# Six edits in a five-stage transformer kernel: fold banks, early clearing, grouped powers, destinations ahead, hand-loaded tables, and reciprocal roots by logarithm and exponential

## The chip, the cores and the metric

One core of one Trainium2 chip. The metric is the device time of one execution in microseconds; the median of several runs stands for a kernel.

## The reference

The input is 16 batches of 512 samples in 250 columns. What is computed, cut to what matters here:

```python
h = alpha * (dct(x)[:64] @ W + b)              # 250 tokens of 256 numbers a batch
h = h + attn0(layernorm(h))                    # 16 heads of 64, rotary, causal softmax
h = h + ffn0(layernorm(h))                     # 8 experts, the best one a token, gelu
h = h + attn1(layernorm(h))                    # scores * decay ** distance, one head of 256
h = h + ffn1(layernorm(h))                     # 32 experts, four a token, silu, plus a shared expert

def layernorm(x): return (x - mean(x)) / sqrt(var(x) + 1e-5)

def attn1(x):
    q, k, v = x @ Wq.T, x @ Wk.T, x @ Wv.T
    decay = sigmoid(x @ Wd.T + bd)
    weights = exp(log(decay + 1e-8)[:, None] * max(dist - 1, 0)) * (dist > 0)
    return ((q @ k.T / 16 * weights) @ v) @ Wo.T * out_scale
```

Each layernorm needs the reciprocal root of a variance for every token, held as columns of 125 tokens, two columns a batch.

## The kernel before, in words

A batch's 250 tokens are two tiles of 125 rows. The stages follow each other on one core, each with its own instruction streams for TensorE, VectorE (DVE), ScalarE (ACT), GpSimd (POOL) and SyncE (SP), which talk by semaphores. The order within an engine's stream is written out by hand.

**Attention0.** A prologue (the list `PROLOGUE`) makes the basis, the frequency product, the first state (`tok`) and the normalised input (`zz`) of batches 0 and 1, folds the token weights into the six chunks of the query, key and value weights (`fold`, L292 on TensorE, L448 on ScalarE, L585 on VectorE), and makes queries, keys and values of batch 0. All these products go in turn through two PSUM banks (`gen`): a product waits until its bank's last content is read. Four more banks (`PT` of two, `O`, `P`) serve the attention loop alone and are idle until the first scores (L335). Then a loop over the 16 batches, in which SyncE loads x three batches ahead of use (L244).

**Ffn0, routing.** `stage_ffn0` first loads the gate's weights, its bias and constants, the expert weights, and the attention1 weights on SyncE's queue, then clears (zeros) three DRAM regions there: `xe` (16 transfers), `acc` (9) and the padding rows of `out` (2), L838. VectorE goes through the batches: `norm` of the next (L927, which waits for the scatter that last read its slot of four), `choose` of this one, `statistics` two ahead (L916), `place`. POOL raises the variances of each batch to the power -1/2 and scatters each batch's normalised rows by expert into `xs` (L1069).

**Ffn0, tiles.** 39 tiles of 128 rows, each of one expert, through rings of three slots. SyncE loads tile s+3 into a slot when TensorE has turned tile s and VectorE has read its destinations (`load`, L1102: `xgt_full` and `ydest_set`). TensorE goes up(s+1), turn(s+2), down(s); ScalarE gelu(s+1), copy of the turned tile; VectorE `destination(s)`, then `bias2(s)`, then the weights of s+3; POOL scatters the output rows into `ys`.

**Attention1.** A loop of steps k, in which several batches are in work: batch k+3 gets ffn0's rows and its statistics, k+2 is normalised, k+1 makes its values (`pv`), decay and key product G (`pG`), k its scores and output, k-1 its routing for ffn1 (logits `psm`, choice, shared expert's gate and up product `pgu`, silu, a), and k-2 its placing: tags, then eight scatters of its normalised rows (`xr`, two buffers) into `xe` by POOL (L1732). The normalised rows of batch k-1 (L1617) wait for the scatters that last read the buffer. ScalarE's order in a step is xTr (L1560), the decay's exponential (L1563), v, G (L1566), logarithm (L1568), weights' exponential (L1573), the choice's exponentials (L1580), silu (L1585), xT (L1588). The tables of exponential, logarithm and silu are in different sets, and ahead of each a load (ACT_TABLE_LOAD) is placed by the compiler. POOL raises the variances plus eps to -1/2 after its scatters.

**Ffn1.** Clears nothing itself; it works through 32 experts by transfers of `xe`.

Of the kernel before, what the change touches and what calls it, by code (L numbers as in the profile page):

```python
# [4 lines left out]
F32 = mybir.dt.float32  # L5
# [29 lines left out]
JOINED = 128 * 32  # L35
I1 = 128
# [54 lines left out]
class Step:  # L91
# [6 lines left out]
    def gen(self, name):  # L98

        i, b = (self.i, self.b) if isinstance(self.i, int) else (1, 2 + self.par)  # L100
        k = len(PROLOGUE) + sum(len(in_batch(e)) for e in range(b)) + in_batch(self.b).index(name)
        per_two = len(in_batch(2))
        return k % 2, k // 2 + 1 + per_two * (self.i - i)
# [11 lines left out]
class Start:  # L115


    def gen(self, name):
        k = PROLOGUE.index(name)
        return k % 2, k // 2 + 1  # L120
# [6 lines left out]
def stage_attention0(nc, g, x, w):  # L127

    ctx = ExitStack()
    with ctx:  # L130
# [44 lines left out]

        loaded = sem("loaded")
        oT_high = sem("oT_high")
# [25 lines left out]
        ln_stat, ln_mv, ln_eps, ln_pow = (sem(n) for n in ("ln_stat", "ln_mv", "ln_eps", "ln_pow"))  # L203

# [24 lines left out]
        def _(sp):  # L229
# [3 lines left out]
            for n, src in enumerate(chunks):  # L233
                if n == SLOTS:
                    for b in range(2):
                        bank, k = Start().gen(("freq", b))
                        sp.wait_ge(emptied[bank], k)
                        sp.dma_start(xin[:, :, :], x_of(b + 1)).then_inc(x_in, 16)
                if n >= SLOTS:
                    bank, k = Start().gen(("fold", n - SLOTS))  # L240
                    sp.wait_ge(filled[bank], k)
# [6 lines left out]

            body(Step(0, 0))
            body(Step(0, 1))  # L250
            with sp.Fori(1, B // 2 - 2) as i:
                body(Step(i, 0))
                body(Step(i, 1))
            body(Step(B // 2 - 2, 0))

        @block.tensor
        def _(pe):
# [34 lines left out]
            def fold(s, name):  # L292

                g, done = fill(s, name)
                n = name[1]
                pe.wait_ge(w_in[n % SLOTS], 16 * (n // SLOTS) + 16)
                for c in range(DC):
                    mm = pe.matmul(g[:, :], basis[:, c, :], wraw[:, n % SLOTS, CHUNK * c:CHUNK * c + CHUNK],
# [108 lines left out]
            basis_turned(st, ("basis", 0))  # L407
            for b in range(2):
                freq_product(st, ("freq", b), b)
                tok_product(st, ("tok", b), ("freq", b))  # L410
                spread_rstd(st, ("zz", b), b)
            after(st, ("zz", 0))
            for u in PROLOGUE[7:]:
                if u[0] == "fold":
                    fold(st, u)
                else:
                    after(st, ("fold", FOLDS.index((u[0], u[1] // 2))))
                    unit(st, u, 0)
            body(Step(0, 0))
# [8 lines left out]
        def _(act):  # L428
# [19 lines left out]
            def fold_high_out(s, name):  # L448
                bank, n = s.gen(name)
                kind, half = FOLDS[name[1]]  # L450
                at = H * HD * "qkv".index(kind) + CHUNK * half
                act.wait_ge(filled[bank], n)
                act.copy(wB[:, at:at + CHUNK], gen[bank][:, :])
                act.copy(wA[0:KF, at:at + CHUNK], gen[bank][0:KF, :]).then_inc(fold_high, 1)
# [67 lines left out]
            st = Start()  # L522
            act.wait_ge(loaded, LOADED)
            act.copy(g.upb[:, :], cst[0:HT, C_UP:C_UP + HT])
            basis_out(st, ("basis", 0))
            for b in range(2):
                freq_out(st, ("freq", b))
                tok_out(st, ("tok", b), b)
# [1582 lines left out]
```

## Time and profile before

| | us |
|---|---|
| median of three runs | 1360.7 (1360.55 to 1364.36) |
| the profiled execution | 1363.73 |
| its span | 1361.9 |

| stage | from, us | to, us |
|---|---|---|
| prologue of attention0 | 7.7 | 73.0 |
| attention0, 16 batches | 73.0 | 649.9 |
| ffn0, routing | 649.9 | 746.2 |
| ffn0, 39 tiles | 762.0 | 884.0 |
| attention1, steps to the last batch's scores | 888.7 | 1138.8 |

Over the span TensorE (PE) is busy 77%, VectorE 59%, ScalarE 49%, POOL 66%. These shares are means over stages with different limits. In the rows below, a timeline row gives the start, the duration, the engine, the line of the kernel, the operation with its output and inputs, and in brackets the idle time before it with what ended that.

### The profile page before, as it was taken

What the parts mean: (1) busy time and instruction counts of PE and PEld (TensorE: products, weight loads), DVE (VectorE), ACT (ScalarE), POOL (GpSimd) and SP (SyncE); (2) the same over time, 40 slices, a digit from 0 to 9 for tenths busy, and PEclk for the clock granted to TensorE, in tenths of its full rate; (3) what the DMA queues carried; (4) which work ended last, traced back from release to release, by engine and by line L of the source; (5) the groups of instructions that cost most, each with busy time, mean ns of one, the idle gap of its engine ahead of it and who ended that gap; (6) DMA issues with size and microseconds to landing.
All of it is one profiled execution on the core that took longest, in us unless ns stands there. A gap on an engine that the chain in (4) does not pass through costs nothing. (4 is left out here: it accounts for less than half of the span.)

```text
span 1361.9 us, 25636 instructions
## 1 busy us (share of the span) xinstructions
PE 1048.3 (77%) x6866; PEld 823.3 (60%) x6867; DVE 800.3 (59%) x3572; ACT 662.4 (49%) x1855; POOL 899.4 (66%) x937
## 2 busy tenths in 40 slices
PE   5589999999999999998465577767777875288850
PEld 3267777777777777776354455556666664276630
DVE  1577777777777777764567233336787866133422
ACT  2167677777777777776010233226556663122210
POOL 0399889899998998993366133403667777567870
PEclk9799999999999999999555799979999998599985
DMA  3200000000000000000895222211333211289979
GB/s 119 75 17 16 16 16 16 15 15 15 15 15 15 15 8 8 0 2 1 246 300 170 80 82 80 67 57 49 98 95 90 69 24 27 70 201 236 233 139 371
DMA packets 90583, 108.43 MB, mean 80 GB/s; under 512 B 25680, under 2 KB 76424, under 8 KB 90396
## 3 DMA queue, kind: packets, MB, share of 16 engines
q1 hardware_dynamic: 58956, 82.23, 19.2%
q0 software_dynamic: 31568, 25.51, 9.5%
q8 instruction: 25, 0.41, 0.1%
q14 instruction: 34, 0.28, 0.1%
HBM read 59.21 MB, written 57.58 MB: 86 GB/s over the span
## 5 line engine op out<-in xcount | busy, mean ns | idle before, releaser
L476 ACT ACTIVATE pr<-sm,nmax 125x125 f32<-125x125 f32 (+1 forms) x512 | 224.7, 444 | 3.9 <-DVE nmax L620 3.8
L716 POOL TENSOR_TENSOR pr<-pr,rinv 125x250 f32<-125x250 f32 (+1 forms) x256 | 203.3, 816 | 16.7 <-DVE rinv L627 16.7
L704 POOL TENSOR_TENSOR rot<-rot,cst 128x500 f32<-128x500 f32 x128 | 150.7, 1177 | 71.0 <-DVE rot L638 69.5
L1732 POOL DMA_INDIRECT xe<-c_xr,c_rowi x128 | 156.6, 1223 | 44.5 <-issue 43.2
L620 DVE CUSTOM_DVE_ANT_0 sm<-Sp,cst 125x125 f32<-125x125 f32 (+1 forms) x512 | 150.0, 349 | 46.5 <-issue 46.5
L483 ACT COPY prT<-PT 125x750 f32<-125x750 f32 x128 | 100.8, 787 | 128.7 <-PE PT L344 128.7
L344 PEld LDWEIGHTS PT<-cst,pr 125*125 125x125 f32 x768 | 93.3, 188 | 52.3 <-issue 50.8
L344 PE MATMUL PT<-cst,pr 125*125 125x125 f32 x768 | 116.6, 288 | 9.9 <-POOL pr L716 9.6
L335 PE MATMUL Sp<-kT,qT 64*125 64x125 f32 (+1 forms) x1024 | 117.0, 347 | 0.2 <-DVE nmax L620 0.2
L373 PE MATMUL Pj<-wo,oT 128*125 128x256 f32 x768 | 102.8, 283 | 1.4 <-DVE oT L605 1.4
L373 PEld LDWEIGHTS Pj<-wo,oT 128*125 128x125 f32 x768 | 99.0, 188 | 5.7 <-DVE oT L605 1.6
L476 ACT ACTIVATION_READ_ACCUMULATOR pr<-sm,nmax 125x1 f32 x512 | 97.3, 190 | 0.0
L357 PE MATMUL O<-prT,v 125*64 125x250 f32 x512 | 82.4, 399 | 13.4 <-DVE oT L605 11.1
L638 DVE STREAM_SHUFFLE rot<-gen 128x500 f32<-128x500 f32 x128 | 92.7, 724 | 0.0
L709 POOL TENSOR_TENSOR qT<-qT,rot 128x500 f32<-128x500 f32 x64 | 81.3, 1270 | 5.0
L323 PE MATMUL gen<-zA,wA 128*128 128x250 f32 x256 | 78.8, 330 | 7.5 <-DVE wB L599 7.3
L709 POOL TENSOR_TENSOR kT<-kT,rot 128x500 f32<-128x500 f32 x64 | 80.1, 1251 | 5.0
L335 PEld LDWEIGHTS Sp<-kT,qT 64*125 64x125 f32 x1024 | 66.3, 185 | 22.4 <-issue 22.4
L324 PE MATMUL gen<-zB,wB 128*128 128x250 f32 x256 | 66.6, 283 | 0.0
L1869 PE MATMUL d_pgu<-d_xT,d_wgu 128*128 128x256 f32 x256 | 62.2, 387 | 0.0
L323 PEld LDWEIGHTS gen<-zA,wA 128*128 128x128 f32 x256 | 49.9, 195 | 12.3 <-issue 5.5
L1906 ACT COPY d_xT<-d_pT 128x512 f32<-128x512 f32 x32 | 18.8, 586 | 78.2 <-PE d_pT L1859 74.5
(268 smaller groups left out, 2515.6 us busy)
## 6 DMA issues: line engine op xcount, KB each, us to landing
xe<-b_zero SPq DMA_DIRECT2D x16, 530.0 KB, 9.3
d_x<-xe SPq DMA_DIRECT2D x32, 265.0 KB, 4.3
d_wgu<-in_L_ffn_w_gate_up_dram SPq DMA_DIRECT2D x32, 256.0 KB, 3.9
xin<-in_x_dram SPq DMA_DIRECT2D x16, 500.0 KB, 3.5
b_xg<-xs SPq DMA_DIRECT2D x39, 128.5 KB, 2.1
acc<-b_zero SPq DMA_DIRECT2D x9, 512.0 KB, 11.1
b_w<-in_L_ffn_W_dram SPq DMA_DIRECT2D x16, 256.0 KB, 6.4
d_wdn<-in_L_ffn_w_down_dram SPq DMA_DIRECT2D x32, 128.0 KB, 4.5
```

The lines of the kernel that those rows point to most:

```text
L323: pe.matmul(g[:, N * a:N * a + N], wA[:, col:col + 128], zA[:, par, :], start=True, stop=False)
L335: mm = pe.matmul(S[0:HT, hd, at:at + HT * (it + 1)], qT[r, s.par, t, at:at + HT], kT[r, s.par, t, 0:HT * (it + 1)], start=True, stop=True)
L344: mm = pe.transpose(PT[0:HT, hd, HT * j:HT * j + HT], pr[:, t % 2, hd, HT * j:HT * j + HT], ident[0:HT, 0:HT])
L373: mm = pe.matmul(P[0:HT, D * it:D * it + D], oT[:, x_part, grp % 2, c, HT * it:HT * it + HT], wo[:, y_part, 2 * grp + c, :], start=(grp + ...
L476: e = act.activation(pr[:, t % 2, hd, c], sm[:, t % 2, hd, c], ACT.Exp, bias=nmax[:, t % 2, it, hd:hd + 1], scale=-1.0, accum_out=sums[:, ...
L483: act.copy(prT[:, :, :], PT[0:HT, :, 0:3 * HT]).then_inc(pt_out, 1)
L620: e = dve.tensor_tensor_reduce(sm[:, t % 2, hd, c], S[0:HT, hd, c], cst[0:HT, C_MASK + HT * (1 - it):C_MASK + N], -HD ** -0.5, 3e38, ALU.a ...
L638: dve.stream_shuffle(rot[:, k % 2, :], gen[bank][:, 0:2 * N], [(i + 16) % 32 for i in range(32)]).then_inc(emptied[bank], 1)
L704: pool.tensor_tensor(turned, turned, cst[:, C_SIN:C_SIN + N].unsqueeze(1).broadcast_to([128, 2, N]), ALU.mult).then_inc(rot_set, 1)
L709: pool.tensor_tensor(to, to, turned, ALU.add).then_inc(roped, 1)
L716: e = pool.tensor_tensor(part, part, rinv[:, t % 2, :, it:it + 1].broadcast_to([HT, 2, HT * (it + 1)]), ALU.mult)
L1732: pool.indirect_dma_start(xe[:, :], bass.IndirectOffsetOnAxis(ap=rowi[:, par, it, c:c + 1], axis=0), xr[:, par, it, :], None, bounds_check ...
```

## The change

1. The six folds get four banks of their own (both halves of `PT`, `O`, `P`) with semaphores of their own, and the prologue's list puts the first two right behind the first `tok`, and others between the later products; ScalarE's and VectorE's order follows the same list.
2. The clears, and the loads of the gate's weights, bias and constants, go to SyncE's queue in attention0's loop, two clears a batch. VectorE writes the zeros once, into the space of the raw weights.
3. In ffn0's routing the loops over batches are written out; statistics run six batches ahead in buffers for all batches, and eps and power are taken for groups of batches (1, 3, 4, 4, 4).
4. In the tiles, destinations are made two tiles ahead, in six cells instead of three; the wait for the output slot goes from `destination` to `bias2`.
5. In attention1, POOL's power goes; ScalarE takes the logarithm and the exponential of -1/2 of it. TensorE makes G behind the logits. ScalarE loads its tables by hand: silu's ahead of silu, that of logarithm and exponential right behind it; the choice's exponentials move behind silu and xT.
6. Tables for attention0, ffn0's tiles and ffn1 are loaded by hand at the start of each.

```diff
-PROLOGUE = [("basis", 0), ("freq", 0), ("tok", 0), ("zz", 0), ("freq", 1), ("tok", 1), ("zz", 1),
-            ("fold", 0), ("fold", 1), ("q", 0), ("fold", 2), ("k", 0), ("q", 1), ("v", 0), ("k", 1), ("fold", 3),
-            ("v", 1), ("fold", 4), ("q", 2), ("fold", 5), ("k", 2), ("q", 3), ("v", 2), ("k", 3), ("v", 3)]
+PROLOGUE = [("basis", 0), ("freq", 0), ("tok", 0), ("fold", 0), ("fold", 1), ("zz", 0), ("freq", 1), ("fold", 2),
+            ("tok", 1), ("q", 0), ("k", 0), ("fold", 3), ("zz", 1), ("q", 1), ("v", 0), ("k", 1), ("fold", 4),
+            ("v", 1), ("fold", 5), ("q", 2), ("k", 2), ("q", 3), ("v", 2), ("k", 3), ("v", 3)]
+FILLED_FIRST = [u for u in PROLOGUE if u[0] != "fold"]
...
+        fold_banks = [PT[:, 0, :], PT[:, 1, :], O[:, :], P[:, :]]
...
             def fold(s, name):
-                g, done = fill(s, name)
                 n = name[1]
+                g, done = fold_banks[n % 4], fold_full
+                wait_for(pe, fold_done, n - 3)
                 pe.wait_ge(w_in[n % SLOTS], 16 * (n // SLOTS) + 16)
...
             body(Step(0, 0))
+            sp.dma_start(g.wgate[:, :, :], w["L0_ffn_Wg"].rearrange("(c p) e -> p c e", p=128)).then_inc(g.gate_in, 16)
...
             body(Step(0, 1))
+            sp.wait_ge(zeros_set, 1)
             with sp.Fori(1, B // 2 - 2) as i:
                 body(Step(i, 0))
+                clear_xe(3 * i - 3)
+                clear_xe(3 * i - 2)
                 body(Step(i, 1))
+                clear_xe(3 * i - 1)
+                clear_acc(i - 1)
             body(Step(B // 2 - 2, 0))
...
+            sp.wait_ge(g.cleared, 16 * (FILLS + ACCROWS // 512 + CAP1 // 128))
...
                     if isinstance(s.b, int) and s.b == 0 and t in (2, 3):
                         weights_low(t - 2)
+                        if t == 3:
+                            dve.wait_ge(w_split, 2)
+                            dve.memset(zeros[:, 0:ZROWS * ROW], 0.0).then_inc(zeros_set, 1)
...
+        POWERS = [(0, 1), (1, 4), (4, 8), (8, 12), (12, 16)]
+        AHEAD = 6
...
+            for b in range(B):
+                if b + 1 < B:
+                    norm(b + 1)
                 choose(b)
-                statistics(b + 2)
-                place(b, b)
...
+                if b + AHEAD < B:
+                    statistics(b + AHEAD)
+                place(b, b % SLOTS)
...
+            act.preload_act_table_set("gelu_and_others")
             act.wait_ge(tabled, 2)
...
-            def destination(s, r, i):
+            def destination(s, n, i):
+                r, at = n % RING, slice(n, n + 1)
                 dve.wait_ge(x_in[r], 16 * i + 16)
-                dve.wait_ge(y_out[r], 16 * i)
...
+            def bias2(s, r, i, par, e):
+                if not (isinstance(s, int) and s < RING):
+                    dve.wait_ge(y_out[r], 16 * i)
                 dve.wait_ge(y_full, s + 1)
...
-                    destination(s, n % RING, (ROUND // RING) * i + n // RING)
-                    bias2(s, n % RING, n % 2, expert(s))
+                    if not (isinstance(s, int) and s + 2 >= TILES0):
+                        destination(s + 2, (n + 2) % ROUND, (ROUND // RING) * i + (n + 2) // RING)
+                    bias2(s, n % RING, (ROUND // RING) * i + n // RING, n % 2, expert(s))
...
+            def power(s):
+
+                if s.later:
+                    act.wait_ge(eps3, s.k + 4)
+                if s.now:
+                    act.wait_ge(eps4, s.k + 1)
+                at = slice(0 if s.later else 1, 2 if s.now else 1)
+                act.activation(logs[:, at, :], rstd[:, at, :], ACT.Ln).then_inc(log_set, 1)
+                act.wait_ge(log_set, s.k + 4)
+                act.activation(rstd[:, at, :], logs[:, at, :], ACT.Exp, scale=-0.5).then_inc(powered, 1)
...
+                if s.later or s.now:
+                    power(s)
+                if s.past:
+                    act.preload_act_table_set("silu_and_others")
+                    act.wait_ge(sgu_full, k)
+                    wait_for(act, sa_set, k - 1)
+                    act.activation(gs[:, :], pgu[:, 0:N], ACT.Silu).then_inc(sgs_set, 1)
+                    act.preload_act_table_set("natural_log_exp_and_others")
+                if s.soon:
+                    act.wait_ge(t3_full, k + 3)
+                    act.copy(xT[:, :, :], halves(pT)).then_inc(t3_out, 1)
                 if s.past:
                     act.wait_ge(nmax_set, k)
...
-                if s.later or s.now:
-                    power(s)
```

## Rows read from the trace of the kernel before

**Rows 1.** Busy by stretch: span; PE, PEld, DVE, ACT, POOL busy; clock, DMA, GB/s

```profile
7.70:73.00 65.30, 42.16 (x98) 24.01 (x98) 27.91 (x62) 12.60 (x27) 16.63 (x15) 0.86 0.22 75
95.00:640.00 545.00, 519.91 (x4228) 406.93 (x4228) 388.60 (x1783) 395.93 (x1291) 478.68 (x493) 1.00 0.04 12
649.90:746.20 96.30, 54.30 (x272) 46.05 (x272) 62.78 (x411) 9.22 (x16) 51.94 (x62) 0.51 0.84 250
762.00:884.00 122.00, 94.94 (x546) 73.23 (x546) 41.00 (x153) 38.78 (x118) 45.40 (x78) 0.98 0.25 75
888.70:1138.80 250.10, 190.73 (x963) 158.17 (x964) 174.05 (x743) 144.90 (x262) 146.45 (x135) 0.92 0.25 67
```

**Rows 2.** Timeline of the prologue: start us, us, engine, line, idle before

```profile
12.45 2.04 PE L280 MATMUL gen<-tokw,freq 65*125 65x256 f32 x4 [0.81 <-ACT freq L439]
...
28.92 5.97 PE L298 MATMUL gen<-wraw,basis 128*128 128x512 f32 x8
...
38.33 1.98 PE L298 MATMUL gen<-wraw,basis 128*128 128x512 f32 x4 [1.56 <-DVE wB L599]
...
73.02 1.62 PE L335 MATMUL Sp<-kT,qT 64*125 64x125 f32 x8
```

**Rows 3.** Timeline of the routing loop of ffn0, VectorE alone

```profile
655.73 0.94 DVE L978 MEMSET b_zero<- 128x1060 f32 x1 [6.12 <-DMA b_bgate<-in_L_ffn_bg_dram]
...
679.04 0.93 DVE L933 TENSOR_SCALAR b_xn<-h,b_mv,b_rstd 125x256 f32<-125x256 f32 x2
```

**Rows 4.** Waits of the routing loop: total us, times, longest

```profile
DVE b_xn L930 <- DMA xs<-b_xn,b_rowi: 16.7, 8, 4.3
```

**Rows 5.** DMA issues of that stretch: times, median us to landing

```profile
xs<-b_xn,b_rowi POOLq DMA_INDIRECT x32, 8.2
```

**Rows 6.** Waits of SyncE's queue in the tile loop of ffn0

```profile
SPq L1102 <- DVE b_ydest L1244: 47.0, 28, 2.5
```

**Rows 7.** Timeline of the tile loop of ffn0

```profile
825.21 0.16 DVE L1244 TENSOR_TENSOR b_ydest<-b_spare,b_xg 128x1 uint32<-128x1 f32 x1
...
828.39 0.44 PE L1130 MATMUL b_pxT<-cst,b_xg 128*128 128x128 f32 x2 [0.54 <-DMA b_xg<-xs]
...
876.75 1.13 PE L1143 MATMUL b_pA<-b_xgT,b_w1s 128*128 128x128 f32 x8 [0.67 <-issue]
...
879.00 1.13 PE L1143 MATMUL b_rps<-b_xgT,b_w1s 128*128 128x128 f32 x8
```

**Rows 8.** ScalarE's groups: table load ahead of one line of attention1

```profile
L1568 ACT ACT_TABLE_LOAD x16 | 20.5, 1283 | 0.3
```

**Rows 9.** Timeline of one step of attention1, and of its tail

```profile
1049.62 0.17 DVE L1662 TENSOR_TENSOR c_xr<-c_e,c_einv 125x8 f32<-125x8 f32 x1
...
1050.31 0.76 DVE L1617 TENSOR_SCALAR c_xr<-h,c_mv,c_rstd 125x256 f32 x2
...
1051.81 0.58 ACT L1560 COPY c_xTr<-c_pT 128x500 f32<-128x500 f32 x1 [4.92 <-PE c_pT L1453]
...
1055.04 0.95 PE L1493 MATMUL c_psm<-c_gT,c_xTr 128*125 128x32 f32 x8
...
1055.24 0.58 ACT L1566 COPY c_G<-c_pG 128x500 f32<-128x500 f32 x1 [0.80 <-PE c_pG L1485]
...
1056.38 0.37 DVE L1612 TENSOR_SCALAR c_rstd<-c_mv 125x2 f32<-125x2 f32 x1
...
1057.12 0.20 ACT L1568 ACTIVATE c_dec<-c_dec 125x2 f32<-125x2 f32 x1
...
1061.57 1.20 POOL L1732 DMA_INDIRECT xe<-c_xr,c_rowi  x1 [0.30 <-issue]
...
1061.72 0.42 DVE L1710 TENSOR_TENSOR c_a<-c_pgu,c_gs 128x250 f32<-128x250 f32 x1 [2.39 <-ACT c_gs L1585]
...
1153.07 1.20 POOL L1732 DMA_INDIRECT xe<-c_xr,c_rowi  x1 [0.30 <-issue]
...
1156.03 1.03 DVE L1617 TENSOR_SCALAR c_xr<-h,c_mv,c_rstd 125x256 f32<-125x256 f32 x2 [4.57 <-DMA xe<-c_xr,c_rowi]
```

More of the change, by code:

```diff
@@ L35 @@
 JOINED = 128 * 32
+FILLS = E1 * CAP1 // (128 * ZROWS)
 I1 = 128
@@ L100, in gen @@
         i, b = (self.i, self.b) if isinstance(self.i, int) else (1, 2 + self.par)
-        k = len(PROLOGUE) + sum(len(in_batch(e)) for e in range(b)) + in_batch(self.b).index(name)
+        k = len(FILLED_FIRST) + sum(len(in_batch(e)) for e in range(b)) + in_batch(self.b).index(name)
         per_two = len(in_batch(2))
@@ L406, in _ @@
             pe.wait_ge(ones_set, 2)
[L407 to L414, printed above, removed]
+            for u in PROLOGUE:
+                if u[0] == "basis":
+                    basis_turned(st, u)
+                elif u[0] == "freq":
+                    freq_product(st, u, u[1])
+                elif u[0] == "tok":
+                    tok_product(st, u, ("freq", u[1]))
+                elif u[0] == "zz":
+                    spread_rstd(st, u, u[1])
+                elif u[0] == "fold":
+                    if u[1] == 0:
+                        after(st, ("basis", 0))
                     fold(st, u)
                 else:
-                    after(st, ("fold", FOLDS.index((u[0], u[1] // 2))))
+                    if u == ("q", 0):
+                        after(st, ("zz", 0))
+                    pe.wait_ge(fold_done, FOLDS.index((u[0], u[1] // 2)) + 1)
                     unit(st, u, 0)
+            pe.wait_ge(fold_done, len(FOLDS))
             body(Step(0, 0))
@@ L522, in _ @@
             st = Start()
+            act.preload_act_table_set("exp_and_others")
             act.wait_ge(loaded, LOADED)
             act.copy(g.upb[:, :], cst[0:HT, C_UP:C_UP + HT])
[L525 to L528, printed above, removed]
-                z_high_out(st, ("zz", b), b, b)
-            for u in PROLOGUE[7:]:
-                if u[0] == "fold":
+            for u in PROLOGUE:
+                if u[0] == "basis":
+                    basis_out(st, u)
+                elif u[0] == "freq":
+                    freq_out(st, u)
+                elif u[0] == "tok":
+                    tok_out(st, u, u[1])
+                elif u[0] == "zz":
+                    z_high_out(st, u, u[1], u[1])
+                elif u[0] == "fold":
                     fold_high_out(st, u)
@@ L1061, in _ @@
             power(1)
-            with pool.Fori(0, B // SLOTS - 1) as i:
-                for q in range(SLOTS):
-                    power(SLOTS * i + q + 2)
-                    scatter(SLOTS * i + q, q)
-            for q in range(SLOTS):
-                if q < SLOTS - 2:
-                    power(B - SLOTS + q + 2)
-                scatter(B - SLOTS + q, q)
+            for b in range(B):
+                if b in (2, 6, 10):
+                    power((b + 2) // 4 + 1)
+                scatter(b, b % SLOTS)
         RING = 3
@@ L1269, in _, with scatter @@
         def _(pool):
-            def scatter(s, r):
+            def scatter(s, n):
+                r = n % RING
+                pool.wait_ge(ydest_set, s + 1)
                 pool.wait_ge(y_set, s + 1)
@@ L1495, in step @@
                     mm.then_inc(l_full, 1)
+                if s.next:
+                    wait_for(pe, sh_added, k - 1)
+                    for half in range(DC):
+                        for c in range(DC):
+                            mm = pe.matmul(pG[:, N * half:N * half + N], wqk[:, c, 128 * half:128 * half + 128],
+                                           xT[:, c, :], start=(c == 0), stop=(c == DC - 1))
+                    mm.then_inc(g_full, 1)
+                if s.past:
                     wait_for(pe, sa_set, k - 1)
```

227 lines of the change are left out of this document (104 added, 123 removed).

## The prediction

> **What bounds the kernel now.** I read the busy table by stretch first, then the timeline, the waits and the DMA issues of each stretch that the change touches. The kernel is a row of stages in which different things end the waits [rows 1]. Of the prologue's 65.30 us TensorE works 42.16, so 23.14 are waits. The attention loop has TensorE busy for 519.91 of 545 us, with a DMA share of 0.04. In the routing loop (96.30 us) no engine is near full, VectorE least far with 62.78, but the DMA share is 0.84. The 39 tiles take 122.0 us, 3.13 each. In attention1 no engine passes 190.73 of 250.1: that is a chain between engines, repeated 16 times. So the change is summed stage by stage. The attention loop, and the expert stage at the end, keep their bounds; of the parts below none shortens them.
>
> **Prologue: own banks and early folds, -17.** Before, all products share two banks in list order; the first fold starts at 28.92 because the normalisation of two batches stands ahead of it, while the basis it needs is out soon after the frequency product that ends at 14.49 [rows 2]. The six folds take 2.98 each in the first pair (5.97 for two), 1.98 later, and a fold's low parts on VectorE hold TensorE 1.56 at one place. With four banks of their own the folds fill the waits of the normalisation. What remains: I estimate one such wait of 1.56 for each of four later units, 6.2 us, so 23.1 - 6.2 = 17. Nothing is added but order. Lower bound -12: the first fold may move by 28.92 - 14.49 = 14.4, less some 2.4 if folds that are at 1.98 now run at 2.98 in the early part (1.0 each, say two or three). Upper bound -23: all waits go. First scores move from 73.02 to about 56.
>
> **Clearing early, 0.** The 16 fills of one scratch, nine of the other and two of the output, with three gate loads, go from the routing stage's SyncE queue into the attention loop's. Their cover is a DMA share of 0.04 over 545 us [rows 1]; they stand behind x loads that are issued a whole batch ahead (545 us hold about 16 batches, 34 us each). The new memset on VectorE is at most the 0.94 us of the old one [rows 3], once, in a loop where TensorE is the bound. Without the cover, a late x load would move each batch; that is rival A. The last clears are issued some batches before the loop's end, so the final wait for them costs nothing.
>
> **Routing, -19.** Three things. The gate's bias arrives late: VectorE starts at 655.73 where the stage starts at 649.90, 5.8 us; its load is now done long before [rows 3]. VectorE waits 16.7 us, eight times, for a slot of normalised rows whose scatter has not landed [rows 4]; landing takes a median of 8.2 us here [rows 5], beside the clears' traffic (share 0.84), against 1.76 in attention1's quiet tail (1154.27 to 1156.03) [rows 9]. With the clears gone only the weights flow, in the first third or so of the stage; I let 3 us stay and take 13.7. Third, statistics run six batches ahead and the powers are raised in groups. Their number of instructions on VectorE is almost the same (fewer additions of eps), so it costs nothing by itself; a power of eight columns does not occur in the trace, but POOL is busy 51.94 of 96.30 [rows 1] and its group is asked for batches ahead. If that cover is missing, each of three groups could cost one norm (0.93 [rows 3]) or two; if the statistics leave the path, as much is won. Net -0.5 +- 2. Sum 5.8 + 13.7 - 0.5 = 19. Bounds: -10 (gate and a quarter of the slots' waits), -23 (both whole).
>
> **Tiles, -21, and gelu's table, -1.3.** SyncE may reload an input slot only after VectorE has made the destinations (ydest) of the tile in it, and waits for it in 28 tiles, 47.0 us in all [rows 6]. VectorE makes ydest(s) behind the bias of tile s-1, which needs the whole tile. So the loop is ydest, load, turn: from the end of ydest at 825.37 to the turn at 828.39 are 3.02 us, and the turn waits for the load [rows 7]. The change makes ydest two tiles earlier, with six cells instead of three, and leaves the waits for landed outputs to the bias. The load is then issued when the turn has read the slot, and is hidden behind two tiles. VectorE's instruction count is the same (41.00 of 122.0 busy). What is left is TensorE's and ScalarE's chain: two up products follow each other in 2.25 us when no load is late [rows 7]; I add 0.2 for the loops' branches and take 2.45. 0.68 saved x 36 tiles would be 24.5; three less for late loads at the loop's turns gives 21. Upper bound: 36 x (3.13 - 2.25) = 31; lower bound -10: half the wait comes back as the new wait of the bias for its output slot. Gelu's table is loaded ahead of the tiles; a load is 1.28 [rows 8], and it lies on the first tile's way: -1.3, by nothing to 1.3.
>
> **Attention1, -23.** ScalarE goes through four tables a step, each load 1.283 with 0.3 us of idle time ahead of all 16 of the group shown (four such groups) [rows 8]. VectorE's product a, which ends the step, waits 2.39 for ScalarE's silu; from the turned rows at 1051.81 to a at 1061.72 are 9.91 us [rows 9]. The step is (1153.07 - 1061.57) / 6 = 15.25 long: the same scatter, six steps on. After, one table holds logarithm and exponential, and a step has two loads, of which one stands ahead of silu and one behind it, while TensorE and VectorE go on. From the end of the copy of G (1055.82) to a were three loads; two go, -2.57. The G product now runs behind the logits, +0.95 [rows 9]. The two new activations of the power are not in the trace at this shape but the logarithm of the same 125x2 is: 0.20 each, with one wait between, +0.45. They need eps, ready at 1056.75, and ScalarE comes to them about 1058, so no new wait. The four small exponentials move behind silu (not counted). ScalarE's loop shortens by 1.2, to 14.1 or less (1.8 and 13.4, if those exponentials count).
>
> What is late next: the rows' buffer (xr). The last of eight scatters of a step is issued until 1062.77, its data have landed 1.76 later, at 1064.53; the next normalised rows for the same buffer may not be written before. This step's were written at 1050.31, so the step cannot be under 14.22 while POOL needs eight scatters of 1.5 each behind the tags (1049.79) [rows 9]. I take 14.2: (15.25 - 14.2) x 13 full steps = 13.7. The first three or four steps have no scatters and only table loads in the way: two or three loads less in each, 2 x 1.283 x 3.5 = 9. Sum 23. POOL loses its power (under 1 us a step, off the path). Bounds: -9 (only the start), -30 (13.7 us a step, and nothing of the buffer).
>
> **The sum.** -17 - 19 - 21 - 1.3 - 23 = -81.3. The profiled execution took 1363.73 us (span 1361.9), 3.0 above the median of three, 1360.7. 1363.73 - 81.3 = 1282.4; against the median, 1279.4. I predict 1279.
>
> **Rivals.** A, the other side: the clears stand ahead of x loads in one queue and in the same engines. If an x load comes so late that each of the 16 batches waits, 5.1 us a batch eat the gain (81 / 16), and the kernel is slower from there. Against it: share 0.04, loads a batch ahead, 34 us of slack. Chance 0.05; in 0.02 of it the price falls short and the gain is just eaten.
>
> B: the tile loop goes on waiting. If the output slot (one scatter and its landing, 8.2 us at worst [rows 5]) or the load takes the place of ydest, the tiles stay at 3.1: 1279 + 21 = 1300. For it: only three output slots, 2.45 x 3 = 7.4 us for bias, issue and landing; against it: DMA share 0.25 here. Chance 0.13.
>
> C: attention1's steps stay at 15.25, since scatters land later than 1.76 in a full loop, or ScalarE waits for eps: 13.7 less, 1293. Chance 0.13.
>
> C2: a switch of tables costs more than its load, and holds the next activation; in this trace it does not, since activations follow loads at once (0.3 idle in 16 [rows 8]). If 1.4 more lay behind the hand-placed load ahead of silu, 13.8 + 1.4 = 15.2 a step, and the gain of the steps goes: 1293. Chance 0.05. The Trainium skill ("ScalarE: Activation LUTs", What ACT_TABLE_LOAD costs) puts a switch at 1283 ns of load and some 1380 ns of drain. The trace shows the first number and not the second.
>
> D: several parts reach their upper bounds, as steps of 13.7 and tiles of 2.3: 1279 - 15 = 1264. Chance 0.09.
>
> **The numbers.** The forecast itself has 0.55, with 1266 to 1297 as its own range. It keeps its median near 1279 because the stages' misses add as independent ones: the half widths are about 5, 6, 10 and 10, together 16. The range takes in B, C, C2 and most of D: 1262 to 1304. Left out are A (0.05), B and C together with another short stage (about 0.05), and the far end of D (0.05). A measurement of this kernel can tell about 0.3% (4 us) from no change. Slower and the same are A, 0.03 and 0.02; faster is the rest, 0.95.
>
> **What would show it.** First scores at 54 to 58 instead of 73.02. No wait for the gate; waits of b_xn for xs at 3 us or less, xs landing in 2 to 4 us; the routing stretch about 77 us. SyncE's wait for ydest gone, the tiles at about 2.45 apart, 100 us in all. In attention1 two loads a step, a step of 14.2, and VectorE's write of xr waiting for the scatter's landing, which it does now only in the tail. The prediction is wrong if the attention loop's batches grow, if the bias of the tiles waits for its output slot, or if silu still ends the step.

## The result, and the profile after

The changed kernel takes 1286.1 us (median of four runs, 1282.2 to 1295.4) where the kernel before takes 1360.9 on the same chip: a ratio of 0.9455, 95% interval 0.9402 to 0.9508. The forecast was 1279 with a range of 1262 to 1304. The profiled execution has a span of 1284.2 us, 77.7 less than before. Its stages, between marks that both traces have (sc is VectorE's product of scores and weights in attention1, one a batch, so it marks the steps):

| stretch (marks) | before | after | change | forecast |
|---|---|---|---|---|
| span's start to first scores | 73.02 | 54.56 | -18.5 | -17 |
| first scores to the last addition to h in attention0 | 575.9 | 576.8 | +0.9 | 0 |
| from there to the first up product (routing, tables) | 114.7 | 95.2 | -19.5 | -19 |
| first to last up product (39 tiles) | 115.4 | 89.0 | -26.4 | -22.3 |
| last up product to the first sc of attention1 | 33.8 | 32.1 | -1.7 | 0 |
| first sc to last sc (15 steps between 16 marks) | 226.1 | 214.3 | -11.8 | -23 |
| last sc to the end | 223.1 | 222.2 | -0.8 | 0 |

The total is near the forecast because terms missed in opposite ways: attention1 gave half, 11.2 us too little, and the tiles (4.1), the prologue and the smaller stretches together gave about 8 too much. That the sum came out within 4 us is luck. The busy table by stretch of the changed kernel (columns as in [rows 1]) shows that the attention loop carries the clears at a DMA share of 0.12 with TensorE as busy as before (96% of the stretch, against 95%), that the routing stretch is at 0.48 instead of 0.84, and that TensorE is busy 85.97 of 90.00 us in the tiles, against 94.94 of 122.0 before.

```profile
7.70:54.56 46.86, 32.44 (x98) 19.75 (x97) 28.38 (x62) 12.50 (x27) 17.19 (x15) 0.83 0.32 107
95.00:620.00 525.00, 501.89 (x4092) 391.93 (x4091) 376.81 (x1730) 384.40 (x1251) 461.33 (x475) 1.00 0.12 38
632.00:705.00 73.00, 51.57 (x261) 43.94 (x261) 55.83 (x380) 9.88 (x17) 45.49 (x48) 0.53 0.48 138
728.00:818.00 90.00, 85.97 (x535) 69.74 (x534) 39.90 (x146) 34.25 (x115) 43.56 (x74) 0.98 0.33 98
850.00:1062.00 212.00, 171.33 (x904) 145.42 (x903) 165.50 (x701) 101.92 (x242) 127.33 (x116) 0.94 0.27 71
```

In the prologue's timeline the first folds start at 13.30 instead of 28.92, and the first scores at 54.56 instead of 73.02 [rows 2].

```profile
13.30 3.60 PE L329 MATMUL PT<-wraw,basis 128*128 128x512 f32 x8
...
54.56 1.62 PE L366 MATMUL Sp<-kT,qT 64*125 64x125 f32 x8
```

Two things changed there. TensorE's waits fall from 23.1 us to 14.4 (stretch less busy time): those for VectorE's low parts wB, which before stand in six places (the first two lines below, total us, times, longest), are down to 0.5. But its busy time falls too, from 42.16 us to 32.44, though it does the same products. The frequency product of batch 1, before (third line) and after (fourth line), shows it, and three of the six folds took 3.5 us before where four of six now take 1.9.

```profile
PE gen L298 <- DVE wB L599: 7.5, 3, 3.0
PE gen L323 <- DVE wB L599: 7.3, 3, 3.1
...
18.53 3.54 PE L272 MATMUL gen<-xin,cst 128*128 128x250 f32 x8
...
17.18 1.86 PE L302 MATMUL gen<-xin,cst 128*128 128x250 f32 x8
```

This is near the ratio of the two levels of TensorE's clock, 1.2 and 2.4 GHz, but the granted clock of the two stretches (0.86 before, 0.83 after) does not tell it, so the reason stays open.

In the routing loop the waits of VectorE (total us, times, longest) for the landed scatters are down to 3.5 us from 16.7 [rows 4], and those for POOL's powers are 3.5, against 2.4 before; the scatters land in a median of 3.9 us instead of 8.2 [rows 5].

```profile
DVE b_xn L960 <- DMA xs<-b_xn,b_rowi: 3.5, 1, 3.5
DVE b_xn L964 <- POOL b_rstd L1068: 3.5, 2, 1.8
...
xs<-b_xn,b_rowi POOLq DMA_INDIRECT x32, 3.9
```

In the tiles the up products (timeline) mostly follow each other every 2.25 to 2.36 us; the mean of all 38 gaps is 2.34, against 3.04 before. SyncE still waits for ydest, 30 times for about 1 us, but TensorE no longer waits for what it loads; against [rows 6, 7].

```profile
806.35 1.16 PE L1158 MATMUL b_rps<-b_xgT,b_w1s 128*128 128x128 f32 x8
808.65 1.16 PE L1158 MATMUL b_pA<-b_xgT,b_w1s 128*128 128x128 f32 x8
810.98 1.16 PE L1158 MATMUL b_rps<-b_xgT,b_w1s 128*128 128x128 f32 x8
813.34 1.13 PE L1158 MATMUL b_pA<-b_xgT,b_w1s 128*128 128x128 f32 x8
...
SPq L1118 <- DVE b_ydest L1262: 29.7, 30, 1.5
```

**Attention1** is where the forecast missed. The busy table of single steps, from one sc to the next (the first column is the step, the second its length, the third TensorE's busy time, then the others as above), shows two kinds:

```profile
866.84:880.04 13.20, 11.10 (x65) 9.46 (x63) 11.89 (x51) 7.19 (x18) 7.95 (x8) 1.00 0.33 86
880.04:899.84 19.80, 15.48 (x64) 12.96 (x63) 12.08 (x51) 7.17 (x18) 11.61 (x11) 0.74 0.39 104
899.84:913.24 13.40, 11.07 (x64) 9.48 (x63) 11.82 (x51) 7.17 (x18) 8.16 (x8) 1.00 0.32 88
913.24:933.94 20.70, 15.51 (x64) 12.98 (x63) 12.53 (x51) 7.18 (x18) 11.62 (x11) 0.75 0.37 97
933.94:947.39 13.45, 11.08 (x64) 9.46 (x63) 12.23 (x52) 7.17 (x18) 8.22 (x8) 1.00 0.30 86
1021.43:1034.72 13.29, 11.07 (x64) 9.47 (x63) 12.12 (x51) 7.18 (x18) 9.52 (x10) 1.00 0.14 28
```

Short steps take 13.2 to 13.9 us, under the forecast's 14.2. Four steps (the fourth, sixth, eighth and tenth) take 19.8, 20.7, 16.8 and 16.65; in the first two TensorE's own work grows from 11.1 to 15.5, at a granted clock of 0.74 and 0.75; in the other two it is 12.7, at 0.90. The timeline of the fourth step, its last scatter before it, and a late step (from 1049.11):

```profile
881.05 1.20 POOL L1769 DMA_INDIRECT xe<-c_xr,c_rowi  x1 [0.30 <-issue]
...
885.25 0.79 DVE L1664 TENSOR_SCALAR c_xr<-h,c_mv,c_rstd 125x256 f32<-125x256 f32 x2 [1.70 <-DMA xe<-c_xr,c_rowi]
...
886.10 1.10 PE L1481 MATMUL c_pT<-cst,c_xr 125*128 125x125 f32 x4 [3.90 <-DVE c_xr L1664]
...
886.99 3.63 PE L1507 MATMUL c_pv<-c_wvo,c_xT 128*125 128x257 f32 x8
...
904.32 1.90 PE L1507 MATMUL c_pv<-c_wvo,c_xT 128*125 128x257 f32 x8
...
1049.11 1.19 POOL L1769 DMA_INDIRECT xe<-c_xr,c_rowi  x1 [0.30 <-issue]
...
1051.81 0.79 DVE L1664 TENSOR_SCALAR c_xr<-h,c_mv,c_rstd 125x256 f32<-125x256 f32 x2 [0.19 <-DMA xe<-c_xr,c_rowi]
```

In the long step VectorE may write xr only at 885.25, 3.0 us after the last scatter left POOL (882.25). TensorE stands idle for 3.90 us, and the value product behind it takes 3.63 us; in the next step it takes 1.90, near the ratio of the two levels that the granted clock has, 1.2 and 2.4 GHz. In the late step the scatter that leaves POOL at 1050.30 has landed by 1051.81, 1.5 us. What differs is the data. From 880 to 995 us the DMA queue of the scatters moves 7608 packets with 7.34 MB, 965 bytes each; from 1010 to 1060 it moves 3836 packets with 0.47 MB, 122 bytes each. By then most experts' rows are full (16 x 250 x 4 / 32 = 500 rows come for an expert on average, and the capacity is 256) and further rows are out of bounds, so nothing is written for them. In the step after a long one VectorE does not wait: in the fifth, the eight scatters have landed at 899.61, and xr is written at 902.98. The forecast had taken its 1.76 us from a late step of the tail [rows 9]. The trace of the kernel before has both times too. From the start of its issue to its landing the last scatter of a step takes 4.0 us at 1015.44 and 2.6 at 1107.34, of which 1.2 are the issue:

```profile
xe<-c_xr,c_rowi POOLq DMA_INDIRECT x1, 4.0
...
xe<-c_xr,c_rowi POOLq DMA_INDIRECT x1, 2.6
```

The tables (groups of ScalarE; busy us, mean ns, idle before) are as forecast: two loads a step, with 0.3 us of idle time ahead of all 16, where there were four [rows 8].

```profile
L1622 ACT ACT_TABLE_LOAD x16 | 20.5, 1283 | 0.3
L1626 ACT ACT_TABLE_LOAD x16 | 20.5, 1283 | 0.3
```

### The profile page after: what moved, and what is told of

It reads as the page before. It is cut to its first block and busy times, and to the rows that moved or that the text cites. A ratio compares the mean times of both kernels' runs of the same rounds, so it can differ in the third digit from the quotient of the medians.

```text
span 1284.2 us, 25616 instructions
## 1 busy us (share of the span) xinstructions
PE 1030.5 (80%) x6866; PEld 817.7 (64%) x6867; DVE 801.0 (62%) x3562; ACT 627.9 (49%) x1863; POOL 877.0 (68%) x907
## 5 line engine op out<-in xcount | busy, mean ns | idle before, releaser
L760 POOL TENSOR_TENSOR pr<-pr,rinv 125x250 f32<-125x250 f32 (+1 forms) x256 | 203.1, 814 | 16.8 <-DVE rinv L667 16.8
L388 PE MATMUL O<-prT,v 125*64 125x250 f32 x512 | 82.4, 399 | 17.2 <-DVE oT L645 13.7
L366 PEld LDWEIGHTS Sp<-kT,qT 64*125 64x125 f32 x1024 | 66.3, 185 | 22.5 <-issue 22.3
L2044 POOL DMA_INDIRECT out_dram<-d_yo,d_dest x32 | 49.8, 1556 | 11.5 <-issue 7.4
```

Source lines behind the costliest of these rows:

```text
L366: mm = pe.matmul(S[0:HT, hd, at:at + HT * (it + 1)], qT[r, s.par, t, at:at + HT], kT[r, s.par, t, 0:HT * (it + 1)], start=True, stop=True)
L760: e = pool.tensor_tensor(part, part, rinv[:, t % 2, :, it:it + 1].broadcast_to([HT, 2, HT * (it + 1)]), ALU.mult)
```

## The experiments

One theory and two rivals stood at the start. T1: attention1's long steps come from the buffer xr, whose copies are freed only when the scatters have landed; TensorE idles, and loses clock on top. The rivals: the loop of two steps makes them (R1), or the clock falls by itself and the waits follow (R2).

**a1_unrolled.**

```diff
-            with eng.Fori(2, B // 2 - 3) as i:
-                for par in range(2):
-                    body(At(2 * i + par, par, i))
...
+            for k in range(-3, B + 2):
+                body(At(k, k % 2))
```

> The changed kernel with attention1's steps 4 to 9 written out instead of run as a loop of two; nothing else differs. In the changed kernel the steps 3, 5, 7 and 9 take 16.65 to 20.7 us, the others 13.2 to 13.9. Theory T1 (a step is long when VectorE waits for the landed scatters of the buffer xr, which has two copies, TensorE idles meanwhile and its granted clock falls): the long steps stay, 214 us from the first to the last sc within 5, total 1280 to 1290. Rival R1 (the loop itself, its branches or the fetching of its instructions, makes the long steps, since 5 to 9 lie in it): they go to about 13.4, 195 us, total about 1266.

Measured: 1282.7 us; ratio to before 0.9383 (0.9337 to 0.9428). From the first to the last sc 211.7 us; the same four steps take 18.0, 17.6, 17.6 and 14.9, and a fifth, later one 17.8. The long steps stay without a loop: R1 falls. The total is 3.4 us under the changed kernel's, less than its own runs differ.

**a1_three_buffers.**

```diff
-        xr = sb("xr", [HT, 2, 2, ROW])
+        xr = sb("xr", [HT, 3, 2, ROW])
...
-                    if not isinstance(k, int) or k >= 3:
-                        dve.wait_ge(scattered[1 - s.par], 16 * 2 * K * (s.half - (1 - s.par)))
-                    scale(k - 1, 1, xr[:, 1 - s.par, :, 0:D], norm4)
+                    if k >= 4:
+                        dve.wait_ge(scattered[(k - 1) % 3], 16 * 2 * K * ((k - 1) // 3))
+                    scale(k - 1, 1, xr[:, (k - 1) % 3, :, 0:D], norm4)
```

> As a1_unrolled, and xr and its row numbers have three copies instead of two, so that a copy is free one step earlier. T1: no wait of xr for landed scatters, all steps from the third on at 13.2 to 13.6, granted clock 1.00 in them, 7.9 + 11.3 + 13 x 13.4 = 193 us from the first to the last sc instead of 214, total about 1265. Rival R2 (the clock falls whatever TensorE waits for, and the waits for landed scatters are its result, since ScalarE and POOL come late after a slow step): steps of 16 to 20 us stay without such a wait, total above 1280. Rival R3 (POOL, with eight scatters of 1.5 us a step, becomes the bound and gives 13.0 or more): not told apart from T1 by the time, but by POOL's idle time, which is then near nothing.

Measured: 1267.7 us, ratio to before 0.9274 (0.9229 to 0.9318); 197.75 us from the first to the last sc. VectorE waits nowhere for a landed scatter. The busy table of the same steps as above:

```profile
869.03:882.23 13.20, 11.12 (x65) 9.47 (x64) 11.91 (x51) 7.19 (x18) 7.95 (x8) 1.00 0.33 86
882.23:897.47 15.24, 12.76 (x64) 10.70 (x63) 12.39 (x52) 7.16 (x18) 11.34 (x11) 0.89 0.47 119
897.47:910.74 13.27, 11.23 (x65) 9.52 (x64) 12.21 (x52) 7.24 (x18) 8.74 (x9) 1.00 0.39 106
910.74:924.29 13.55, 11.15 (x64) 9.40 (x63) 12.47 (x51) 7.10 (x18) 9.95 (x10) 1.00 0.42 114
924.29:937.72 13.43, 11.17 (x64) 9.46 (x63) 12.33 (x51) 7.17 (x18) 10.28 (x10) 1.00 0.44 123
```

The step that had 19.8 has 15.24, the one that had 20.7 has 13.55. So the buffer accounts for 14 us (211.7 to 197.75), as T1 has it, though T1 had 193 with a clock of 1.00 throughout. The step of 15.24 has a granted clock of 0.89 without any wait for a scatter, and so has a late one of 15.2: a part of the clock's falls is not the buffer's, which T1 had not expected. The expectation's third case, POOL as the next bound, is close: from 924 to 1005 us POOL waits only 0.65 us a step for its row numbers, beside eight scatters of 1.5.

**a1_rows_dropped.**

```diff
-                    dve.tensor_scalar(lost[:, :, :], slot[:, :, :], float(CAP), float(2 * E * CAP), ALU.is_ge, ALU.mult).then_inc(placing, 1)
+                    dve.tensor_scalar(lost[:, :, :], slot[:, :, :], 0.0, float(2 * E * CAP), ALU.is_ge, ALU.mult).then_inc(placing, 1)
```

> As a1_unrolled (two copies of xr, 1282.7 us), and every row number of attention1's scatters is put out of bounds, so that the eight scatters of a step are issued as before but write no rows; the routed part of ffn1 is thus left out of the result. T1 with its size (a scatter's data land 3.0 to 3.7 us after its issue while rows are written, and 1.5 to 1.8 once most experts are full, as the late steps' 122 bytes a packet show): no step waits 1 us or more for a buffer, steps of 13.2 to 13.9 throughout, 195 us from the first to the last sc instead of 212. Rival R2 (clock and long steps come without regard to the landing): four or five steps of 17 to 20 stay. The total also loses what ffn1 no longer adds, so the steps decide, not the total.

Measured: 197.85 us from the first to the last sc, with two copies of the buffer; total 1269.0. The longest waits for a landed scatter are 0.4 us, and the last scatter of a step lands 1.2 us after it left POOL. The fourth to sixth steps:

```profile
882.43:897.68 15.25, 12.76 (x64) 10.69 (x63) 12.53 (x52) 7.16 (x18) 11.35 (x11) 0.89 0.18 37
897.68:910.96 13.28, 11.24 (x65) 9.53 (x64) 12.22 (x52) 7.25 (x18) 8.73 (x9) 1.00 0.15 39
910.96:924.59 13.63, 11.21 (x65) 9.45 (x64) 12.54 (x51) 7.16 (x18) 10.04 (x10) 1.00 0.18 40
```

The same instructions, the same POOL time, the same two copies, but no rows written: the same gain as a third copy. It is the time that written rows take to land that makes the steps of 16.65 us and more. Two steps of 15.2 at clock 0.89 are here too, so these falls hang neither on the buffer nor on the rows. R2 falls for the long steps, and is left for those of 15.2.

**a1_pool_power.**

```diff
-                if s.later or s.now:
-                    power(s)
                 if s.past:
                     act.preload_act_table_set("silu_and_others")
...
                     scatter(s.par, 1)
+                if s.later or s.now:
+                    power(s)
```

> The changed kernel with the reciprocal roots of attention1 back on POOL, behind its eight scatters as before; the tables are still loaded by hand, the G product still follows the logits. It tells what the logarithm and exponential on ScalarE bring by themselves. If the gain is that of two table loads (2 x 1.283 a step) and of the order, and not of the place of the power: same total within 5 us, ScalarE's step shorter by 0.45, but POOL needs 12.0 + 0.7 and hands the power over late, so VectorE's xn and xr wait for POOL 0.5 to 1 us in a step of 13.4: total 1285 to 1295. If the place of the power is what matters: steps of 15 or more, total 1300 or more.

Measured: 1282.1 us, ratio 0.9393 (0.9345 to 0.9441): within the spread of the changed kernel's 1286.1, and below the 1285 to 1295 expected. First to last sc 207.4 us, short steps 13.07 instead of 13.4. So the logarithm and exponential on ScalarE bring nothing by themselves.

**a1_three_pool_power.** The two edits above together.

> The version with three copies of xr (1267.7 us; steps of 13.2 to 13.6) with the reciprocal roots of attention1 on POOL again. ScalarE is relieved of two activations (0.45 a step) and POOL gets 0.7. If ScalarE's chain bounds the step: 13.1, as the short steps of the version with POOL's power and two copies, total about 1262. If POOL bounds it (eight scatters of 1.5, the pause with 1.0 and the power: 13.7 and more): 13.7 to 14.5, total 1270 to 1282, and then it is ScalarE's roots that make the three copies pay.

Measured: 1267.0 us, ratio 0.9270 (0.9220 to 0.9320), against 1267.7 with ScalarE's roots. First to last sc 197.3 us, most steps 13.5 (one of 16.8 at clock 0.80, one of 15.0 at 0.89), and now xr waits 0.30 us in most of them for POOL's power. Neither branch of the expectation is met: where the roots are taken makes no difference that can be measured here either.

**a1_four_tables.**

```diff
+                    act.preload_act_table_set("natural_log_exp_and_others")
                     act.activation(dec[:, 3, :], dec[:, 2, :], ACT.Ln).then_inc(ln_set, 1)
                     act.wait_ge(ln_set, k + 2)
+                    act.preload_act_table_set("natural_log_exp_and_others")
```

> The version with three copies of xr with two more table loads a step by hand, ahead of the decay's logarithm and of the weights' exponential, of the table that is loaded already; so four a step, as in the kernel before. Theory: a load costs its 1.283 us on ScalarE's chain, less what waits hide; the one ahead of the logarithm stands behind the copy of G with nothing to wait for, the second too: 2 x 1.283 longer steps, 13.5 to 16.0, 13 x 2.5 = 33 us, total about 1300. Rival (a switch costs 1.4 us more than its load, by a drain): the same here if the drain comes with each load: 2 x 2.66 = 5.3 a step, total about 1337. Rival (the loads are hidden, and the order of the edit is what brought the steps down): total under 1280.

Measured: 1309.2 us, ratio 0.9584 (0.9531 to 0.9636); first to last sc 235.1 us, 37.3 more than with two loads, or 2.49 a step for two loads. Over all the steps 33 had been expected. Most steps are 15.9, whether their granted clock is 0.89 or 0.98, and VectorE's product a waits for silu about 3.1 us in each. ScalarE's timeline after the copy of G:

```profile
936.39 1.28 ACT L1605 ACT_TABLE_LOAD   x1
937.68 0.20 ACT L1606 ACTIVATE c_dec<-c_dec 125x2 f32<-125x2 f32 x1
937.90 1.28 ACT L1608 ACT_TABLE_LOAD   x1
939.20 0.79 ACT L1612 ACTIVATE c_wgt<-dcst,c_dec 125x125 f32<-125x125 f32 x2
...
940.34 1.28 ACT L1619 ACT_TABLE_LOAD   x1
941.64 0.38 ACT L1622 ACTIVATE c_gs<-c_pgu 128x250 f32<-128x250 f32 x1
```

The activation starts 0.01 to 0.02 us after the load ends, also behind the load that really changes the table (940.34). Two loads cost what two loads take. The two extra ones load a table that is there already.

**a1_three_g_first.** On top of three copies, the G product ahead of the logits again.

```diff
                     mm.then_inc(v_full, 1)
+                    wait_for(pe, sh_added, k - 1)
...
                 if s.past:
                     pe.wait_ge(t4_out, k)
```

> The version with three copies of xr (1267.7 us) with the G product ahead of the logits again, as in the kernel before. If ScalarE's chain through G bounds the step, G comes 0.95 earlier and the steps go from 13.5 to about 12.6 or to POOL's 13.3: total 1255 to 1266. If VectorE's choice (logits to hots) or TensorE bounds it: steps of 14.3, total about 1278. If neither: within 3 us of 1267.7.

Measured: 1266.1 us, ratio 0.9267 (0.9220 to 0.9313), the lowest of all, but only 1.6 under the version with the changed order, less than can be told. Steps are shorter, 12.45 to 13.15, and 14.4 to 14.65 in four steps in which the granted clock is 0.88; 192.5 us from the first to the last sc instead of 197.75. So G behind the logits, a part of the change, did not help here: it lengthens a step by some 0.4 us.

**tiles_in_turn.**

```diff
-                    if not (isinstance(s, int) and s + 2 >= TILES0):
-                        destination(s + 2, (n + 2) % ROUND, (ROUND // RING) * i + (n + 2) // RING)
+                    destination(s, n, (ROUND // RING) * i + n // RING)
```

> The changed kernel with the destinations of a tile made in its own turn again, as before, but still in six cells and with the wait for the output slot at the bias. Forecast theory: the loop from ydest through SyncE's load to the turn is back, 3.0 a tile instead of 2.28, +25 to +28 us, total about 1312. Rival: the six cells and the later wait for the output slot were the gain, or gelu's table: the tiles stay at 2.3 to 2.5, total under 1295.

Measured: 1318.6 us, ratio 0.9661 (0.9603 to 0.9719), 32.5 over the changed kernel. First to last up product 121.3 us instead of 89.0, every second or third tile at 3 to 4 us again. The destinations made ahead are at least the whole gain of the tiles. Why this version is 6 us slower in them than the kernel before (115.4) stays open.

**clears_late.**

```diff
-                clear_xe(3 * i - 3)
-                clear_xe(3 * i - 2)
...
             g.ATTENTION1_IN = 16 * (len(loads) + 1)
+            sp.wait_ge(zeroed, 2)
+            for n in range(FILLS):
...
```

> The changed kernel with the 27 clears back on SyncE's queue in ffn0's routing, behind its weights; the gate's loads stay early, statistics and powers stay grouped. Theory: the scatters of the normalised rows land in 8 us again beside the clears, and VectorE waits for slots 13 us or so again: the stretch from the last addition of attention0 to the first up product, 95.2 us in the changed kernel, takes 106 to 110, total 1296 to 1300. Rival: the written-out loop and the statistics ahead hide the landing now, and the clears cost nothing there: total 1283 to 1288. In attention0 a gain of under 2 us at most, if its clears cost anything.

Measured: 1299.0 us, ratio 0.9515 (0.9466 to 0.9564), 12.9 over the changed kernel. From the last addition to the first up product 109.0 us instead of 95.2. The waits for landed scatters, up to 700 us, and the landing:

```profile
DVE b_xn L954 <- DMA xs<-b_xn,b_rowi: 15.5, 7, 3.7
...
xe<-b_zero SPq DMA_DIRECT2D x16, 530.0 KB, 10.8
...
xs<-b_xn,b_rowi POOLq DMA_INDIRECT x32, 8.3
```

Over the whole stretch these waits are 21.2 us, ten of them. So the clears are worth 13.8 of the stretch's 19.5 us. The other 5.7 fit the gate, whose loads no run put back: VectorE's idle time at the stage's start is 0.41 us instead of 6.12 [rows 3].

**stats_two_ahead.**

```diff
-        POWERS = [(0, 1), (1, 4), (4, 8), (8, 12), (12, 16)]
-        AHEAD = 6
+        POWERS = [(b, b + 1) for b in range(B)]
+        AHEAD = 2
```

> The changed kernel with statistics only two batches ahead and one power for each batch, in the written-out loop. Forecast: the groups and the lead are worth 0.5 +- 2 us, since all the instructions but a few additions stay: total within 4 us of 1286. Rival: the lead matters, as the trailing batches without statistics have nothing to hide the waits for ranks in, or POOL's single powers hold up norm: 5 us or more slower. Rival on the other side: the group of three and four keeps norm waiting for POOL (3.5 us in the changed kernel) and single powers are faster by some 3 us.

Measured: 1285.2 us, ratio 0.9403 (0.9353 to 0.9453); the stretch takes 95.5 us instead of 95.2. The groups and the lead bring nothing.

**folds_old_order.** The list of the prologue as before, the four banks kept.

```diff
-PROLOGUE = [("basis", 0), ("freq", 0), ("tok", 0), ("fold", 0), ("fold", 1), ("zz", 0), ("freq", 1), ("fold", 2),
+PROLOGUE = [("basis", 0), ("freq", 0), ("tok", 0), ("zz", 0), ("freq", 1), ("tok", 1), ("zz", 1),
...
```

> The changed kernel with the list of the prologue in the old order (first fold behind both batches' normalisation) and the folds still in their own four banks. Forecast theory: the early place of the folds is what fills TensorE's waits, and the banks only allow it: first scores back at 68 to 72 instead of 53.5 to 58, total some 13 us more, about 1298. Rival: the two shared banks were the stall, and banks alone give it all: first scores at 58 or less, total 1282 to 1288.

Measured: 1290.9 us, ratio 0.9464 (0.9413 to 0.9515). First scores at 63.26; in the eleven profiles with the new list they come at 53.4 to 58.0, median 56.5. So the version with banks alone is 73.0 - 63.3 = 9.8 us earlier than before, and the order brings 6.8 more: neither the theory (68 or later) nor its rival (58 or earlier) had it, it is both. The waits tell them apart. With the banks alone those for wB fall from 14.8 us to 1.2, those for POOL's rstd stay at 6.1, and 8.9 for VectorE's rot come instead; with the new list those for rstd are gone. But 6.4 of the 9.8 us are shorter products and not waits (busy 35.79 us against 42.16), and they begin ahead of the first fold (batch 1's token product takes 1.10 us instead of 2.04), so the banks are not shown to have made them. The profiles with the new list differ by 4.6 us among themselves, and there is one with the old list.

## Why the prediction was right, and where it was wrong

**Prologue: right in size, by luck.** Forecast -17, measured -18.5 in the profiled execution and -16.5 by the median of the eleven. The failing step is the sum of the waits: 23.1 us less 6.2 that stay. 14.4 stay, so the waits gave 8.7, and the other 9.7 are shorter products, a term that the forecast held at nothing. It had also taken the folds at 1.98 us each after the first pair, from one row [rows 2], where the three that follow take 3.5, and the hold by wB at 1.56 in one place, where there are six with 14.8 us. The waits that stay, 5.6 for VectorE's rot and 6.8 for its zB, were not in the estimate.

**Clearing: right.** No batch of attention0 grows (35.5 to 35.8 us in the steady part, before and after); rival A is out. The x loads' median landing goes from 3.5 to 4.0 us, and nobody waits for it.

**Routing: right.** Forecast 5.8 for the gate, 13.7 for the slots; measured 13.8 for the clears, and 5.7 is what is left for the gate. Grouping the powers: nothing, as forecast.

**Tiles: right mechanism, short by 4 us.** The mis-sized term is the tile's period: 2.45 was taken, 2.34 is measured, which is 4 us over the tiles, so half of the 0.2 allowed for the loops' branches was not there. The period before was 3.04 between up products, not 3.13, but the 3 us set aside for late loads make up for that. Rival B is out. ydest is still waited for by SyncE, but by 1 us a tile that TensorE does not see. Gelu's 1.3 is not shown: the first gelu starts 1.28 us sooner after the first up product (2.06 instead of 3.33), but the third up product does not come sooner (5.15 us after the first, against 5.08).

**Attention1: wrong by half, and the failing step is the landing time.** The forecast has -23 and the trace -11.8. Its two parts: the first three steps gave -8.2 (forecast 9). The other twelve gaps between sc's gave -3.6 (185.5 to 181.9) against a forecast of -13.7. The forecast named the right next limit, xr behind its scatters, but sized it with the 1.76 us of a tail step, in which few rows are written; in the four long steps it is 2.35 to 3.65 us (915.45 to 919.10 in the sixth step). The trace of the kernel before would have told: with the 2.8 us that it shows at 1015.44 (4.0 less 1.2) the forecast's own sum, as an estimate, is 14.22 + 2.8 - 1.76 = 15.3 us a step, which leaves no gain while rows are written. Rival C had that sentence ("scatters land later than 1.76") and its price, and the twelve gaps come out at 15.16 us on average, close to its 15.25. What nobody had priced is a second cost: in the fourth and sixth steps TensorE, after its wait for xr, goes on at half clock, so that in the fourth 1.7 us of wait became 6 us of step. That the floor was put at 14.2 was an error too: without a late landing a step at full clock takes 13.2 to 13.6, near the lower end (13.4) of what the forecast had for ScalarE's loop.

**Table loads: the sum stands, the dearer switch does not.** Two of four loads gone were taken at 2 x 1.283; the undoing costs 2.49 a step. Here the activation follows 0.02 us after the load, so rival C2 is out. The Trainium skill ("ScalarE: Activation LUTs", What ACT_TABLE_LOAD costs) adds a drain of some 1380 ns to each switch; the measurement decides against it for this pattern.

**The logarithm and exponential** were costed at 0.45 on ScalarE's chain and paid for by the loads; with POOL's power in their place the kernel takes the same time. What makes attention1 faster is two loads less and, with a third copy of xr, the landing out of the way. The hand-placed loads of the other stages and the place of the choice's exponentials were not undone one by one.

What stays open: why the granted clock falls to 0.88 or 0.89 in single steps that no wait explains (15.24 in the version with three copies, 14.6 in four steps with G first). That costs 1.5 to 2 us each time. In the step of 15.24 TensorE stands idle for 2.06 us ahead of the transposition of xr, and just as long in the step of 13.55, whose clock is 1.00. In the kernel before such falls cost nothing, as TensorE waits there for VectorE's a, which waits for ScalarE; a step at 0.89 took no longer than the one ahead of it at 1.00:

```profile
1001.10:1016.56 15.46, 11.09 (x64) 9.47 (x63) 12.09 (x52) 9.43 (x17) 11.29 (x11) 1.00 0.37 104
1016.56:1031.79 15.23, 12.77 (x64) 10.54 (x63) 11.81 (x51) 9.42 (x17) 10.87 (x11) 0.89 0.37 101
```

## What to carry to other kernels

A landing time has to be read in the stretch in which it will matter, with the bytes beside it: the same scatter lands 1.5 us after it left POOL when most of its rows are out of bounds and 2.3 to 3.7 us after it in the long steps, in which they are written. When a chain gets shorter, the next limit is often the number of copies of a buffer that a late transfer frees, and one more copy is cheap: here it gave 15 us (1282.7 to 1267.7), where the shorter chain had given 11.8. A list of many edits should be undone one by one: of these, the reciprocal roots on ScalarE, the grouped powers and G behind the logits brought nothing. And here a lower clock cost time only where the other engines waited for TensorE.

## What was not expected of the hardware

In the fourth step a wait of under 2 us ahead of TensorE cost more through the clock than by itself. With a granted clock of 0.74 over the step, the value product took 3.63 us instead of 1.90 and G's took 3.50 instead of 1.94, and TensorE's busy time rose from 11.1 to 15.5 us, after 3.9 us of idleness where short steps have about 2 (1.83 ahead of the same transposition in the step that follows). It is not always so: in the tenth step of the version without the loop TensorE was idle for 3.38 us at the same place, the granted clock stayed at 1.00, and the step took 14.87 us, 1.6 more than the short ones. What decides whether the clock falls is not shown.

```profile
974.02:988.89 14.87, 11.07 (x64) 9.41 (x63) 12.52 (x52) 7.11 (x18) 10.97 (x11) 1.00 0.36 96
```
